# One message tile in eight found by mask matmuls over the table in SBUF, instead of gathered from DRAM

**Profile.** How to read it: one execution, slowest core, us unless ns; L and a number is a source line. 1 busy time by engine, 2 the same in 40 slices (tenths; PEclk the granted TensorE clock), 3 DMA queues, 4 the chain that set the end, 5 groups by cost and what they waited for, 6 DMA issues and landing times.

```text
span 9979.6 us, 133465 instructions
## 1 busy us (share of the span) xinstructions
PE 4719.2 (47%) x35424; PEld 3435.8 (34%) x35425; DVE 3853.6 (39%) x6733; ACT 2172.7 (22%) x3149; POOL 7406.9 (74%) x7827
## 2 busy tenths in 40 slices
PE   5666666656666666566666662333322322222222
PEld 3444444444444444344444442222222222222222
DVE  4444444444444444444444442222222223232322
ACT  2222222222222222222222221111111111111111
POOL 6777777767777777677777776777777767777777
PEclk8666666666666666676666675555555555555555
DMA  2111111111111111111111111111111111111111
GB/s 61 34 34 34 34 33 34 34 32 34 34 34 34 34 33 34 32 41 40 41 40 33 41 39 30 34 34 34 34 31 30 34 32 28 28 28 28 28 27 27
DMA packets 520951, 339.21 MB, mean 34 GB/s; under 512 B 305797, under 2 KB 382758, under 8 KB 520726
## 3 DMA queue, kind: packets, MB, share of 16 engines
q0 software_dynamic: 250080, 256.58, 13.6%
q1 hardware_dynamic: 231160, 49.72, 2.4%
q10 hardware_dynamic: 39648, 32.12, 1.0%
HBM read 301.68 MB, written 32.11 MB: 33 GB/s over the span
## 4 chain that ended last, share of the span: by engine, by line
POOL 67%; issue 25%; PE 3%; DVE 2%; ACT 1%; POOLq 1%; DMA 1%; DVEq 1%; ACTq 0%; SPq 0%
POOL gath L429 67%; PE pre L624 1%; PE sums L632 0%; DVE hot L814 0%; PE pre L640 0%; PE pre L744 0%; PE hotT_ps L617 0%; DVEq L321 0%; POOLq L426 0%; DMA gath<-msg_table,idx 0%; DMA gath<-rel_table,idx 0%; PE hotT_ps L744 0%; PE x_sums L686 0%; ACT hotT L461 0%; POOLq L317 0%
## 5 line engine op out<-in xcount | busy, mean ns | idle before, releaser
L429 POOL DMA_INDIRECT gath<-msg_table,idx x4689 | 4446.2, 948 | 1523.7 <-issue 1520.3
L429 POOL DMA_INDIRECT gath<-rel_table,idx x3126 | 2958.1, 946 | 1029.6 <-issue 1028.1
L632 PE MATMUL sums<-m,r_hot 128*128 128x128 f32 x3136 | 766.0, 421 | 2018.8 <-DVE m L1073 2018.8
L632 PEld LDWEIGHTS sums<-m,r_hot 128*128 128x128 f32 x3136 | 702.6, 329 | 2078.5 <-DVE m L1073 2044.9
L871 DVE TENSOR_TENSOR pre<-pre,gath 128x512 f32<-128x512 f32 x588 | 411.5, 700 | 1889.1 <-SPq L369 1685.7
L624 PE MATMUL pre<-a,hotT 128*128 x14112 | 851.1, 230 | 535.0 <-ACT hotT L461 535.0
L473 ACT ACTIVATE m<-pre 128x512 bf16<-128x512 f32 x588 | 351.1, 597 | 3245.5 <-DVE pre L871 3220.1
L640 PE MATMUL pre<-w_e_diag,attr 128*128 (+1 forms) x1176 | 954.5, 906 | 205.2 <-issue 177.9
L617 PE MATMUL hotT_ps<-ident_b,hot 128*128 128x128 bf16 x4704 | 478.0, 262 | 1123.6 <-DVE hot L814 1122.3
L617 PEld LDWEIGHTS hotT_ps<-ident_b,hot 128*128 128x128 bf16 x4704 | 356.2, 117 | 1818.7 <-DVE hot L814 1797.1
L624 PEld LDWEIGHTS pre<-a,hotT 128*128 128x128 bf16 x14112 | 746.1, 121 | 650.9 <-issue 626.1
(11 more groups left out here) (129 smaller groups left out, 4238.9 us busy)
## 6 DMA issues: line engine op xcount, KB each, us to landing
gath<-msg_table,idx POOLq DMA_INDIRECT x4689
gath<-rel_table,idx POOLq DMA_INDIRECT x3126, 2.4
attr<-in_edge_attr SPq DMA_DIRECT2D x588, 64.0 KB
rel_table<-rel_buffer ACTq DMA_DIRECT2D x98, 256.0 KB, 2.1
idx<-src_sb SPq DMA_DIRECT2D x588, 4.0 KB
idx<-rel_sb SPq DMA_DIRECT2D x392, 4.0 KB, 1.7
msg_table<-b_rows ACTq DMA_DIRECT2D x21, 224.0 KB, 2.5
xaT<-in_xT SPq DMA_DIRECT2D x1, 1568.0 KB
```

Source lines behind the costliest of these rows:

```text
L429: pool.indirect_dma_start(gath[:, b * TILES + u, :], None, table, bass.IndirectOffsetOnAxis(ap=idx[b][:, u:u + 1], axis=0)).then_inc(S["ga ...
L632: last = nc.tensor.matmul(to[:, 0:parts.shape[2]], hots[:, u, :], parts[:, u, :], start=u == 0, stop=u == TILES - 1)
```

**Timings so far.**

- time, median of 3: 9963.76 us
- the profiled execution's own time, and its span: 9981.36 us, 9979.6 us
- TensorE matmul busy: 4719.2 us (47%)
- VectorE busy: 3853.6 us (39%)
- ScalarE busy: 2172.7 us (22%)
- GpSimd busy: 7406.9 us (74%)
- chain that ended last: GpSimd 67%, issue 25%, TensorE 3%
- sums matmuls of the relation layers: first windows, second windows: 3136, 768
- DMA: 339.21 MB, mean 34 GB/s

**Task.**

```python
def _L0_gnn_ref(x, edge_index, edge_attr, msg_w, msg_b, upd_w, upd_b):   # 3 layers
    for l in range(num_layers):
        x_i = x[dst]
        x_j = x[src]
        m_in = jnp.concatenate([x_i, x_j, edge_attr], axis=1)
        m = jax.nn.relu(m_in @ msg_w[l] + msg_b[l])
        agg = jax.ops.segment_sum(m, dst, num_segments=n)
        u_in = jnp.concatenate([x, agg], axis=1)
        x = jax.nn.relu(u_in @ upd_w[l] + upd_b[l])
    return x

def _rgcn_layer(h, src, dst, etype, bases, coef, wself, bias):           # 2 layers
    W = jnp.einsum('rb,bio->rio', coef, bases)
    hproj = jnp.einsum('ni,rio->rno', h, W)
    msgs = hproj[etype, src]
    agg = jax.ops.segment_sum(msgs, dst, num_segments=h.shape[0])
    return agg + h @ wself + bias

x = _layernorm(x + _L0_gnn_ref(x, edge_index, edge_attr_16, ...), axis=-1)
x = _layernorm(x + _L1_gnn_ref(src, dst, edge_type_8, x, ...), axis=-1)
```

**Change tried.** In the message layers GpSimd fetches seven tiles of a chunk. For the eighth, VectorE compares a broadcast row of source numbers (without the two bits that tell four neighbouring windows apart) with the partition's place, which gives 13 masks; TensorE multiplies each mask by four windows of the table, which stays in SBUF in three bf16 parts, and sums all in one PSUM bank; VectorE picks the right one of the four candidates of each edge. Each layer's table is split into its three parts ahead of the chunks. The transposed one-hot matrix is no longer made by TensorE transposes from VectorE's one-hot: ScalarE makes it from a broadcast row of places as relu(1 - |place - partition|). The message sums take two float32r parts, as the relation sums did; `sums` has one PSUM buffer where it had two. Indices for the message gathers come from DRAM. Two broadcast loads a chunk are added.

```diff
+FETCHED = TILES - 1
+CANDIDATES = 4
+    STEPS_HI = -(-NW // CANDIDATES)
+    NODE_BITS = (NP - 1).bit_length()
+    CANDIDATE_BITS = (CANDIDATES - 1) * P
...
+        b3 = sb("b3", [P, 3, NW, D], BF16)
...
+        hot = [sb(f"hot{q}", [P, TILES, P], F32R) for q in range(2)]
+        apart = sb("apart", [P, TILES, P], BF16)
+        hotT = [sb(f"hotT{q}", [P, TILES, P], BF16) for q in range(2)]
...
+        mask = [sb(f"mask{q}", [P, STEPS_HI, P], BF16) for q in range(2)]
...
-        sums = [pb(f"sums{q}", [P, TILES * D]) for q in range(2)]
+        sums = pb("sums", [P, TILES * D])
+        found = pb("found", [P, TILES * D])
...
 # SyncE
+            def load_places(c, n, q):
+                sp.wait_ge(M["hotT_built"], n)
+                sp.dma_start(place[q][:, :], place_dram[ds(c, 1), :].to_broadcast([P, CHUNK])
+                             ).then_inc(M["place_loaded"][q], 16)
+            def load_row(c, n, q):
+                sp.wait_ge(mask_built, n - 1)
+                sp.dma_start(row[q][:, :], row_dram[ds(c, 1), :].to_broadcast([P, P])).then_inc(row_loaded[q], 16)
...
 # GpSimd
-                        gather(M, msg_table[l % 2], l, i, b, "z_done")
+                        gather(M, msg_table[l % 2], l, i, b, "z_done", FETCHED)
...
 # ScalarE, msg_ahead
-                act.wait_ge(M["hotT_done"], n + 1)
-                act.activation(hotT[:, :, :], hotT_ps[:, :, :], ACT.Copy).then_inc(M["hotT_copied"], 1)
+                act.activation(apart[:, :, :], at, ACT.Abs, bias=minus_place[:, 0:1]).then_inc(M["apart_made"], 1)
+                act.wait_ge(M["apart_made"], n + 1)
+                act.wait_ge(M["pre_done"], n + 1)
+                act.activation(hotT[q][:, :, :], apart[:, :, :], ACT.Relu, bias=one_col[:, :],
+                               scale=-1.0).then_inc(M["hotT_built"], 1)
...
-                act.activation(m3[q][:, :, 0:D], z, ACT.Relu).then_inc(M["hi_done"], 1)
+                act.activation(m2[q][:, :, 0:D], z, ACT.Relu).then_inc(M["hi_done"], 1)
-                act.activation(m3[q][:, :, D:2 * D], z, ACT.Copy).then_inc(M["mid_done"], 1)
...
+            def split_rows(l):
+                with act.Fori(0, NG) as j:
+                    group = b_rows[:, ds(j * GROUP, GROUP), :]
+                    act.activation(b3[:, 0, ds(j * GROUP, GROUP), :], group, ACT.Copy).then_inc(split_hi, 1)
+                    act.wait_ge(split_rest, NG * l + j + 1)
+                    act.activation(b3[:, 1, ds(j * GROUP, GROUP), :], group, ACT.Copy).then_inc(split_mid, 1)
...
 # TensorE
+            def find(q, steps):
+                for i in steps:
+                    wins = min(CANDIDATES, NW - CANDIDATES * i)
+                    for k in range(3):
+                        last = nc.tensor.matmul(
+                            found[:, 0:wins * D], mask[q][:, i, :],
+                            b3[:, k, CANDIDATES * i:CANDIDATES * i + wins, :].rearrange("p w d -> p (w d)"),
+                            start=i == 0 and k == 0, stop=i == STEPS_HI - 1 and k == 2)
+                return last
...
-                transposes(hotT_ps, hot[q]).then_inc(M["hotT_done"], 1)
+                pe.wait_ge(mask_built, n + 1)
+                pe.wait_ge(found_taken, n + 1)
+                find(q, range(STEPS_HI)).then_inc(found_done, 1)
...
-                    pe.wait_ge(S["agg_added"], n + 1)
+                    pe.wait_ge(S["agg_added"], n + 2)
                     pe.wait_ge(S["lo_done"], n + 3)
-                    sum_up(sums[q], hots[q], parts[q]).then_inc(S["sums_done"], 1)
+                    sum_up(sums, hot[q], m2[q]).then_inc(S["sums_done"], 1)
...
 # VectorE
+            def build_mask(q, loads):
+                dve.wait_ge(row_loaded[q], 16 * loads)
+                nc.vector.tensor_tensor(mask[q][:, :, :], lows,
+                                        row[q][:, :].unsqueeze(1).to_broadcast([P, STEPS_HI, P]),
+                                        ALU.is_equal).then_inc(mask_built, 1)
+            def pick(n, c):
+                dve.wait_ge(found_done, n + 2)
+                nc.vector.tensor_tensor(picked[:, :, :], found[:, 0:CANDIDATES * D].rearrange("p (w d) -> p w d", d=D),
+                                        picks[:, ds(c, 1), :].rearrange("p a w -> p (a w)").unsqueeze(2)
+                                        .to_broadcast([P, CANDIDATES, D]), ALU.mult).then_inc(found_taken, 1)
+                dve.wait_ge(found_taken, n + 2)
+                nc.vector.tensor_reduce(gath[:, ds((c % BUFFERS) * TILES + FETCHED, 1), :]
+                                        .rearrange("p a d -> p (a d)"),
+                                        picked[:, :, :].rearrange("p w d -> p d w"),
+                                        AX.X, ALU.add).then_inc(found_picked, 1)
+                dve.wait_ge(found_picked, n + 1)
...
             def msg_front(n, m, q, c, win):
+                pick(n, c)
                 dve.wait_ge(M["pre_done"], n + 3)
...
-                nc.vector.scalar_tensor_tensor(z, z, 0.0, m3[q][:, :, 0:D], ALU.max,
-                                               ALU.subtract).then_inc(M["rest_done"], 1)
-                dve.wait_ge(M["mid_done"], n + 1)
-                nc.vector.tensor_tensor(m3[q][:, :, 2 * D:], z, m3[q][:, :, D:2 * D],
-                                        ALU.subtract).then_inc(M["lo_done"], 1)
+                nc.vector.scalar_tensor_tensor(m2[q][:, :, D:], z, 0.0, m2[q][:, :, 0:D].bitcast(F32), ALU.max,
+                                               ALU.subtract).then_inc(M["lo_done"], 1)
+                build_mask(q, m + 2)
                 add_extra(M, visits_b, c, n, q, w0, w1)
```

More of the change, by code:

```diff
@@ L22 @@
 F32R = mybir.dt.float32r
+I16 = mybir.dt.int16
 I32 = mybir.dt.int32
@@ L54, in gnn_kernel @@
     LAST = [min(max(-(-edges // P) - (NCH - BUFFERS + b) * TILES, 1), TILES) for b in range(BUFFERS)]
-    GATHERS = [(QUADS - 1) * TILES + n for n in LAST]
+    MSG_LAST = [min(n, FETCHED) for n in LAST]
+    STEPS_HI = -(-NW // CANDIDATES)
+    NODE_BITS = (NP - 1).bit_length()
+    CANDIDATE_BITS = (CANDIDATES - 1) * P
+    assert LAYERS == 3
     assert QUADS > 1
@@ L61, in gnn_kernel @@
     NORM_STEPS = 13
-    LATE = 3 + LAYERS + 4 * RLAYERS
-    LOADED = 16 * 3
+    LATE = 2 + LAYERS + 4 * RLAYERS
+    LOADED = 16 * 4
     FIRST_LOADED = 16 * (1 + 3 * LAYERS)
@@ L104, in gnn_kernel @@
         start_id = sb("start_id", [P, NW], I32)
+        minus_id = sb("minus_id", [P, NW], I32)
+        one_col = sb("one_col", [P, 1], F32)
         ident_f = sb("ident_f", [P, P], F32)
@@ L111, in gnn_kernel @@
         b_rows = sb("b_rows", [P, NW, D], F32)
+        b3 = sb("b3", [P, 3, NW, D], BF16)
         agg = sb("agg", [P, NW, D], F32)
         xres = sb("xres", [P, NW, D], F32)
+        early = xres[:, :, :].rearrange("p w d -> p (w d)")
+        src_sb, dst_sb = (early[:, k * NCH * TILES:(k + 1) * NCH * TILES].bitcast(I32) for k in range(2))
+        assert 2 * NCH * TILES <= NW * D
         w_ij_all = sb("w_ij_all", [D + 1, LAYERS, 2 * D], F32)
@@ L132, in gnn_kernel @@
         gath = sb("gath", [P, BUFFERS * TILES, D], F32)
-        hot = [sb(f"hot{q}", [P, TILES, P], BF16) for q in range(2)]
-        hotT = sb("hotT", [P, TILES, P], BF16)
-        x_hotA = sb("x_hotA", [P, TILES, P], BF16)
+        hot = [sb(f"hot{q}", [P, TILES, P], F32R) for q in range(2)]
+        place = [sb(f"place{q}", [P, CHUNK], I16) for q in range(2)]
+        apart = sb("apart", [P, TILES, P], BF16)
+        hotT = [sb(f"hotT{q}", [P, TILES, P], BF16) for q in range(2)]
         x_hotT = sb("x_hotT", [P, TILES, P], BF16)
[L137 to L140, removed]
+        x_hotB = sb("x_hotB", [P, TILES, P], F32R)
         m2 = [sb(f"m2_{q}", [P, TILES, 2 * D], F32R) for q in range(2)]
@@ L149, in gnn_kernel @@
         rel_rows = [rel_buffer[:, k, :] for k in range(GROUP)]
+        place_i = agg[0:PAIRS, :, :].rearrange("p w d -> p (w d)")[:, 0:CHUNK].bitcast(I16)
         chunk_dst = rel_buffer[0:PAIRS, :, :].rearrange("p k d -> p (k d)")[:, 0:2 * CHUNK].bitcast(I32) \
             .rearrange("p (a e) -> p a e", a=2)
+        spare = rel_buffer[:, :, :].rearrange("p k d -> p (k d)")
+        src_last = spare[0:PAIRS, 2 * CHUNK:2 * CHUNK + 2 * P].bitcast(I32)
+        row_f = spare[0:PAIRS, 2 * CHUNK + 2 * P:2 * CHUNK + 4 * P]
+        candidate = spare[:, 2 * CHUNK + 4 * P:2 * CHUNK + 4 * P + NCH].bitcast(I32)
+        w_tmp = spare[0:D, 2 * CHUNK + 4 * P + NCH:2 * CHUNK + 4 * P + NCH + NR * D] \
+            .rearrange("p (r d) -> p r d", d=D)
+        picks = sb("picks", [P, NCH, CANDIDATES], BF16)
+        row = [sb(f"row{q}", [P, P], F32) for q in range(2)]
+        mask = [sb(f"mask{q}", [P, STEPS_HI, P], BF16) for q in range(2)]
+        picked = sb("picked", [P, CANDIDATES, D], F32)
+        lo_id = sb("lo_id", [P, STEPS_HI], I32)
         zeros = sb("zeros", [P, GROUP, D], F32)
-        squares = sb("squares", [P, GROUP, D], F32)
+        squares = a_rest
```

(141 more changed lines are left out.)

94 lines of the change are left out of this document (51 added, 43 removed).

**Forecast.** The prediction took TensorE to bound the message layers: 588 chunks at 9.15 us, 5,380 us, plus some 260 us of table steps, about 5,640 us instead of 5,970, a gain of 330 us; hence 9,630 us, range 9,250 to 10,000 us.

**Outcome.** New time over old: 0.9356, so faster.

The changed kernel takes 9322.09 us (median of four runs, 9320.71 to 9323.61), the kernel before 9964.3 us: a ratio of 0.9356, with a 95% interval of 0.934 to 0.9372. It is 642 us faster. The prediction had 9,630 us, with a range of 9,250 to 10,000 us.

What follows compares the result with a forecast made beforehand.

Steps and rivals of the forecast that it cites:

- the case that the forecast only named on its way: Message layers: were GpSimd still the limit, a chunk would take 7 x 1.273 = 8.9 us, the kernel losing 745 us.
- the limit passes to TensorE, at about 9.15 us a chunk: Message layers: TensorE replaces GpSimd as the limit, 588 chunks at 9.15 us each making 5,380 us.
- The 5,640 us that were forecast for these layers: Message layers: 5,380 us of chunks plus some 260 us of table steps, instead of 5,970 us before.
- The search was put at 4.75 us: TensorE, each message chunk: 36 added matmuls of 256 columns at about 128 ns and three short ones, 4.75 us.
- The starts and waits, 0.5 us: TensorE, each message chunk: about 0.5 us of starts and waits on top of 7.8 us of work.
- the 1.01 us of the 24 matmuls: TensorE, each message chunk: 24 expansion matmuls at the full clock, 1.01 us.
- 8.3 us had been summed: TensorE's message chunk without a second window: 7.8 us of work plus about 0.5 us of starts and waits.
- A second window: A quarter of the message chunks: two more products and a wait for VectorE, some 3.3 us.
- 260 us of them: Table steps between message chunks, until now hidden behind the gathers, come into the open for lack of slack, some 260 us.
- The granted clock went up with the load as forecast: Message layers: TensorE's granted clock, 0.6 to 0.7 before, stays near full once TensorE hardly pauses.
- The slower outcome: Clock stays near 0.66: TensorE's 7.8 us become about 11.8, chunk some 13 us, kernel about 11,600 us; slower, chance 0.22.
- VectorE, put at 7.5 us a chunk: Message layers: VectorE gains mask and pick, loses one split and the second-window build; some 7.5 us a chunk, under TensorE.

**Why the prediction's direction was right and its limit wrong.**

**The main cause.** GpSimd's gathers set the message layers before the change and still set them after it: 585 gathers fewer, at 1.25 us each, are 731 us, and 642 us of them arrived; 82 us came back as longer gaps between the gathers that stayed. With eight tiles fetched again and all the rest of the change in place, the kernel took 9982.24 us, and nothing of the gain was left. With one gather a chunk left out of the old kernel and nothing else changed, so that one tile in eight lacks its source rows, it took 9268.46 us.

**Direction and range.** That fewer gathers make the kernel faster was forecast for the right reason, but only half of the gain, 330 us, because the limit was taken to pass to TensorE. What came is the case that the forecast only named on its way: GpSimd still the limit, 745 us less. That alone would be 9,219 us, outside the range of 9,250 to 10,000 us; the stalls brought the time back into it. So it is luck, and not the mechanism, that the measured 9322.09 us lies inside. The 745 us were a little high themselves: 1.273 us a gather spreads GpSimd's waits at the start and between the layers over all gathers, while its steady rhythm is 1.25 us.

**The step that failed: "the limit passes to TensorE, at about 9.15 us a chunk".** With only four tiles fetched, so that GpSimd had time to spare, the changed kernel's message layers took 5,048 us: 7.87 us a chunk between the table steps (the updates of seven finished windows that come between chunks). GpSimd needs 8.74 us for seven gathers, or 5,125 us for all 4,104. TensorE came close, but stayed under it: three gathers a chunk fewer made the kernel only another 199 us faster. The 5,640 us that were forecast for these layers were 5,263 us. Three terms of TensorE's chunk were mis-sized:

- The search was put at 4.75 us. It took 4.18 us in the timeline and 4.02 us on the chain that ended last. The price of 128 ns for 256 columns came from batches of eight matmuls, 0.62 us for 128 columns and 0.82 us for 192. The granted clock was 1.00 there, which is the upper level, 2.4 GHz. At one column a cycle the columns alone are 8 x 128 / 2.4 = 0.43 us and 8 x 192 / 2.4 = 0.64 us; the other 0.19 and 0.18 us belong to the batch as a whole, and the forecast charged an eighth of them to every one of 39 matmuls. The search has 36 x 256 + 3 x 64 = 9,408 columns, 3.92 us, and 0.26 us over. That one column takes one cycle, 0.42 ns, fits the rows: the search has 7,872 columns more than the batch of eight times 192 and took 3.36 us longer, 0.43 ns a column. The Trainium skill, "TensorE: Matmul & The Clock Gate", section "Wait — 56ns, not 53.3ns?", gives N / 2.4 GHz plus about 2.5 ns from start to start of matmuls at the full clock; by that an estimate of the search is 36 x 109.2 + 3 x 29.2 = 4,020 ns. The trace agrees: 4.02 us on the chain, of which these are four pieces (start, duration, instruction):

```profile
4126.59 0.70 PE pre L712 x24
4127.29 0.93 PE sums L720 x8
...
4128.80 1.10 PE pre L739 x2
4129.90 4.02 PE found L729 x39
```

- The starts and waits, 0.5 us, and the 1.01 us of the 24 matmuls that add the destination part (the expansions) were too much: back to back, the next batch starts before the profile's end of the last (with four tiles fetched, a search ended at 1,395.24 us by the profile, and the expansions behind it began at 1,395.07 us). The 24 expansions took 0.86 us in the timeline and 0.70 us on the chain. A chunk whose destinations lie in one window took 6.5 us on average in the run with four tiles fetched, where 8.3 us had been summed.
- A second window, for a chunk whose destinations reach into the next window of nodes, was put at 3.3 us and cost 5.3 us in the same run (11.8 against 6.5 us). It comes in about a quarter of the chunks and took back part of what the first two terms gave.

**The table steps.** The sum put 260 us of them in the open, on top of a chunk that TensorE sets. With four tiles fetched, so that GpSimd waits for the others, they cost about 400 us together with the two changes of layer. In the changed kernel GpSimd runs ahead by four chunk buffers, and most of that stays hidden: its longer gaps grew by 82 us in all. Some 17 us of that lie at the start of the first layer, most of it where ScalarE and VectorE split the table's seven groups before the first chunk. The timeline there:

```profile
85.50 0.56 DVE L1191 TENSOR_TENSOR b_rows<-b_rows,b  x1
...
97.19 0.94 POOL L499 DMA_INDIRECT gath<-msg_table,idx  x1 [0.30 <-issue]
...
99.67 0.62 DVE L1194 TENSOR_TENSOR b<-b_rows,b  x1 [0.88 <-ACT b L655]
...
103.47 5.47 PE L729 MATMUL found<-b,mask 128*128 128x256 bf16 x39
...
111.73 0.94 POOL L499 DMA_INDIRECT gath<-msg_table,idx  x1 [13.60 <-DVE pre L985]
```

GpSimd had filled its four buffers by 98 us and stood still for 13.6 us until VectorE had added the first chunk's rows; the first search, 5.47 us, is part of that wait. Another 57 us lie in the third layer, whose steps for each group of windows follow close on one another: 13 gaps of 3 to 7 us. Not all of this is owed to the added work: in the old kernel with one gather a chunk less, the third layer already had 12 gaps of 1 to 5 us, 31 us in all. The two waits between layers were as before (22 and 21 us against 23 and 23).

A step can cost TensorE more than the step's own time. After the one that ended at about 3,885 us TensorE had nothing to do for 5.9 us, and the granted clock was 0.50 for the 4.1 us that followed:

```profile
3890.72 2.07 PE L739 MATMUL pre<-w_e_diag,attr 128*128 128x512 f32 x2 [5.94 <-issue]
3892.58 5.32 PE L729 MATMUL found<-b,mask 128*128 128x256 bf16 x39
```

In a chunk at 1,505 us, at a granted clock of 1.00, the same work took 1.10 and 4.18 us, 2.1 us less in all. GpSimd waited 3.6 us just before this stretch and 6.3 us just behind it for VectorE's additions.

**What held.** The granted clock went up with the load as forecast, from 0.68 to 0.95 over the message layers, with TensorE's busy time up from 61% to 87% of the stretch; with the search cut to 3 matmuls a chunk and the rest kept, TensorE was 67% busy and the clock 0.66. The slower outcome, some 11,600 us at a clock that stays near 0.66, did not come about. VectorE, put at 7.5 us a chunk, was busy 70% of the stretch, 6.3 us of the 8.88 us a chunk, and the mask took 1.88 us where 2.0 had been estimated. The relation layers did not move.

**What stays open.** Of the 82 us of new gaps, 34 us came in the old kernel too when it lost one gather a chunk. The rest of the change costs 54 us beside that kernel. Cutting the search to 3 matmuls a chunk made the changed kernel 31 us faster, but its clock fell too, so the shares of TensorE, VectorE and the steps in those 54 us were not told apart.

**What to carry to other kernels.**

When one engine sets a steady rhythm, ask of added work first whether the other engines' chunk stays under that rhythm; and expect some stalls even so: here the added work took back 54 us of the 695 us that the missing gathers alone brought. Take its size from a run in which the rhythm engine has been relieved, for such a run shows the other engines' chunk directly. A batch of matmuls shows a cost of its own of some 0.2 us in the profile; take it off before the price of one matmul is carried over to a long batch. And price the one-off pauses against the depth of the buffers: most of the 400 us that the steps and changes of layer cost with GpSimd relieved stayed hidden behind four chunks of gathers.

**What the runs showed of the hardware.**

- The gathers kept their pace beside twice the traffic: 948 ns at 35 GB/s, 949 ns at 73 GB/s, with VectorE's busy time up from 45% to 70% of the message layers.
- With more matmuls TensorE's other work became cheaper. The edge product's 1,176 matmuls were busy for 954.5 us at a granted clock of 0.68 over the message layers and for 714.3 us at 0.95, the 14,112 expansion matmuls for 851.1 and 527.5 us. TensorE's busy time grew by 5650.2 - 4719.2 = 931 us, though the search alone was busy for 2536.7 us and the dropped transposes had been busy for only 478.0 + 136.9 = 614.9 us; the sums in two parts for three changed too.
- The granted clock fell in a pause behind a table step: it was 1.00 up to the step's end, 0.50 from 3,890.7 to 3,894.8 us, after 5.9 us without a matmul, and 0.98 in the 3.2 us of search behind that.
- 38 of the search's 39 weight loads, 4.06 us in the timeline, lay wholly within its matmuls' 4.18 us; the first ran at 1,505.29 us, while the edge product's matmuls were shown busy until 1,505.88 us. The Trainium skill, "TensorE: Matmul & The Clock Gate", section "Architectural detail: the array is 16× 32×32, not 1× 128×128", says that TensorE's queue can pull weight loads ahead of matmuls in flight; the trace agrees, by those numbers.
